# Running maxima over graph neighbours: extras get a sixth row of maxima, emptied and merged once per chunk

### What is the reference?

```python
# x: 8192 x 128 float32; adj: 8192 x 8192 int32 of 0 and 1, about 64 ones per row, diagonal set
# layer 0
vals = max over j with adj[i, j] != 0 of x[j, :]      # per row i and feature
x = layernorm(x + vals)
# layer 1: graph attention
h = x @ W
e = leaky_relu((h @ a_src)[:, None] + (h @ a_dst)[None, :], 0.2)
att = softmax(where(adj > 0, e, -1e9), axis=1); small entries (< 1e-4) set to 0, scaled by the row's count
x = layernorm(x + elu(h + att @ h))
```

### What was edited?

A sixth row of `best` (`best_x`) takes the extras. It is filled with the least float32 at the start of each chunk, behind the merge before. `keep_extra` now waits ahead of its maximum for the extra before it (`x_maxed`), and no longer behind it for its own; it no longer waits for `pair_kept[0]`. The merge at a chunk's end goes over six rows, three and three, and waits for the solo's and the extras' last maxima first. The tile `low_g`, used only ahead of the chunks, now shares `best`'s memory.

```diff
--- before.py
+++ after.py
@@ -28,6 +28,7 @@
 ALPHA = 0.2
 EPS = 1e-5
 FLOOR = -1.0e38
+LEAST = -3.4028234663852886e38
 NO_LOGIT = -1.0e20
 TINY = 1.0e-30
 FAINT = 2.0 ** -60
@@ -86,7 +87,8 @@
         code = sb0("code", [P, 4, BLOCKS, CHUNK], BF16)
         sel_x = sb0("sel_x", [P, BLOCKS, CHUNK], BF16)
         sel_y = sb0("sel_y", [P, CHUNK], BF16)
-        best = sb0("best", [P, BLOCKS, CHUNK], F32)
+        best = sb0("best", [P, BLOCKS + 1, CHUNK], F32)
+        best_x = best[:, BLOCKS, :]
         pen_o = sb0("pen_o", [P, TILES, GCOLS], BF16)
         rank_w = sb0("rank_w", [P, P], BF16)
         cap_k = sb0("cap_k", [P, P + PICKS], F32)
@@ -100,7 +102,7 @@
         word_f = sb0("word_f", [1, 1], F32)
         edge = sb0("edge", [P, 3], F32)
         picks = sb0("picks", [1, 4, 1], I32)
-        low_g = sb0("low_g", [P, GROUPS, F], F32)
+        low_g = best.rearrange("p b c -> p (b c)")[:, 0:GROUPS * F].rearrange("p (g f) -> p g f", f=F)
         low_p = sb0("low_p", [P, F], F32)
         low_c = sb0("low_c", [P, 4], F32)
         gone = sb0("gone", [1, 4, F], F32)
@@ -193,6 +195,7 @@
         x_first = sem("x_first")
         x_gathered = sem("x_gathered")
         x_maxed = sem("x_maxed")
+        x_emptied = sem("x_emptied")
         layer0_done = sem("layer0_done")
         m_xin = [sem("m_xin0"), sem("m_xin1")]
         m_taken = sem("m_taken")
@@ -929,14 +932,13 @@
                 dve.tensor_scalar(sel_x[:, q, :], code[:, slot, q, :], cap_k[:, PICKS:PICKS + 1], 128.0 - PICKS,
                                   ALU.min, ALU.is_equal).then_inc(x_first, 1)
 
-            def keep_extra(nth, b):
+            def keep_extra(nth):
                 dve.wait_ge(x_gathered, nth)
-                dve.wait_ge(pair_kept[0], b + 2)
-                dve.tensor_tensor(best[:, 0, :], best[:, 0, :], ps_x[:, :], ALU.max).then_inc(x_maxed, 1)
-                dve.wait_ge(x_maxed, nth + 1)
+                dve.wait_ge(x_maxed, nth)
+                dve.tensor_tensor(best_x, best_x, ps_x[:, :], ALU.max).then_inc(x_maxed, 1)
                 carry(dve)
 
-            def keep_extras(more, slot, q, b):
+            def keep_extras(more, slot, q):
                 with dve.If(more > 0):
                     rounds = rounds_of(dve, more)
                     base = dve.snap(slots, min_val=1, max_val=MAX_SLOTS)
@@ -947,8 +949,8 @@
                             dve.tensor_scalar(sel_y[:, :], code[:, slot, q, :],
                                               cap_k[:, bass.ds(e + PICKS, 1)], code_k[:, bass.ds(e + PICKS, 1)],
                                               ALU.min, ALU.is_equal).then_inc(x_sel, 1)
-                            keep_extra(base + e - 1, b)
-                    keep_extra(base + rounds - 1, b)
+                            keep_extra(base + e - 1)
+                    keep_extra(base + rounds - 1)
                     dve.reg_add(slots, slots, rounds)
 
             select(0, 0, 1)
@@ -957,6 +959,11 @@
                     m = c * GROUPS + g
                     dve.wait_ge(picks_ready, m + 2)
                     word = read_picks(dve, three_apart[g])
+                    if g == 0:
+                        dve.wait_ge(maxima_kept, c + 1)
+                        dve.memset(best_x, LEAST).then_inc(x_emptied, 1)
+                        dve.wait_ge(x_emptied, c + 1)
+                        carry(dve)
                     for k in range(PICKS):
                         j = g * BLOCKS + k
                         b = c * CU + j
@@ -966,7 +973,7 @@
                                 select_first(three_apart[g], 0)
                         keep_pair(b, j, c, 0)
                         if j > 0:
-                            keep_extras(*late, b)
+                            keep_extras(*late)
                             if k == 0:
                                 dve.sem_inc(groups_done, 1)
                         if k + 2 < PICKS:
@@ -985,12 +992,16 @@
                                 select_first(three_apart[g], k + 1)
                 for p in range(2):
                     dve.wait_ge(pair_kept[p], (c + 1) * CU + 1)
-                dve.tensor_tensor(best[:, 0:2, :], best[:, 0:2, :], best[:, 2:4, :], ALU.max).then_inc(maxima_step, 1)
+                carry(dve)
+                made = dve.snap(slots, min_val=1, max_val=MAX_SLOTS)
+                dve.wait_ge(solo_kept, (c + 1) * CU + 1)
+                carry(dve)
+                dve.wait_ge(x_maxed, made)
+                dve.tensor_tensor(best[:, 0:3, :], best[:, 0:3, :], best[:, 3:6, :], ALU.max).then_inc(maxima_step, 1)
                 dve.wait_ge(maxima_step, 2 * c + 1)
                 dve.tensor_tensor(best[:, 0, :], best[:, 0, :], best[:, 1, :], ALU.max).then_inc(maxima_step, 1)
                 dve.wait_ge(maxima_step, 2 * c + 2)
-                dve.wait_ge(solo_kept, (c + 1) * CU + 1)
-                dve.tensor_tensor(nodes[:, bass.ds(c * CHUNK, CHUNK)], best[:, 0, :], best[:, 4, :], ALU.max
+                dve.tensor_tensor(nodes[:, bass.ds(c * CHUNK, CHUNK)], best[:, 0, :], best[:, 2, :], ALU.max
                                   ).then_inc(maxima_kept, 1)
             dve.wait_ge(maxima_kept, CHUNKS + 1)
             dve.wait_ge(sel_ready, TOTAL * RANKS + 1)
```

### What did one profiled run look like?

How to read it: one execution, slowest core, us unless ns; L and a number is a source line. 1 busy time by engine, 2 the same in 40 slices (tenths; PEclk the granted TensorE clock), 3 DMA queues, 4 the chain that set the end, 5 groups by cost and what they waited for, 6 DMA issues and landing times.

```text
span 6651.0 us, 124560 instructions
## 1 busy us (share of the span) xinstructions
PE 5777.4 (87%) x34535; PEld 3505.1 (53%) x34535; DVE 6073.3 (91%) x7121; ACT 4909.3 (74%) x7996; POOL 5.9 (0%) x35
## 2 busy tenths in 40 slices
PE   4999989999999999999999999995777777777777
PEld 2444434444444444444444444444777777777776
DVE  7999989999999999998999899996999999999997
ACT  6777767767777777776777677674888888888886
POOL 0000000000000000000000000000000000000000
PEclk9999999999999999999999999997888888888888
DMA  3333333333333333333333333332222221222222
GB/s 105 102 96 94 97 86 92 95 90 93 94 93 94 96 94 92 102 99 88 99 94 103 91 93 97 91 93 75 70 70 69 69 69 63 73 66 69 69 66 64
DMA packets 313712, 574.54 MB, mean 86 GB/s; under 512 B 35634, under 2 KB 169542, under 8 KB 312902
## 3 DMA queue, kind: packets, MB, share of 16 engines
q1 hardware_dynamic: 304244, 561.01, 29.8%
q10 hardware_dynamic: 8658, 4.23, 0.3%
HBM read 422.60 MB, written 141.43 MB: 85 GB/s over the span
## 4 chain that ended last, share of the span: by engine, by line
PE 65%; DVE 15%; issue 11%; ACT 5%; DVEq 2%; ACTq 0%; DMA 0%; SPq 0%
PE ps L683 43%; PE ps L829 10%; DVE best L918 6%; PE ps L821 6%; PE ps L666 3%; PE ps L675 3%; DVE best L935 3%; DVE wts L1141 2%; ACT wts L575 2%; ACT wT L595 2%; ACT pen L581 1%; DVEq L261 0%; DVE sel_all L907 0%; DVEq L984 0%; PE ps L782 0%
## 5 line engine op out<-in xcount | busy, mean ns | idle before, releaser
L683 PE MATMUL ps<-sel_all,parts 128*128 128x512 bf16 x15600 | 3778.1, 382 | 127.3 <-DVE best L918 100.6
L918 DVE TENSOR_TENSOR best<-best,ps 128x1024 f32<-128x1024 f32 x2048 | 2482.8, 1218 | 150.3 <-PE ps L683 126.2
L683 PEld LDWEIGHTS ps<-sel_all,parts 128*128 128x128 bf16 x15600 | 1462.4, 98 | 1808.3 <-DVE best L918 260.2
L448 ACT ACTIVATE code<-ps 128x512 bf16<-128x512 f32 x1050 | 623.8, 594 | 1103.7 <-PE ps L675 1005.4
L829 PE MATMUL ps<-hid,wT 128*128 128x128 f32 x8192 | 1086.6, 292 | 43.6 <-ACT wT L595 43.6
L829 PEld LDWEIGHTS ps<-hid,wT 128*128 128x128 f32 x8192 | 1048.8, 209 | 55.4 <-ACT wT L595 55.4
L821 PE MATMUL ps<-identf,wts 128*128 128x128 f32 x4096 | 580.6, 292 | 423.4 <-DVE wts L1141 423.4
L907 DVE TENSOR_SCALAR sel_all<-code,cap_k 128x2560 bf16<-128x2560 bf16 x833 | 735.2, 883 | 59.6 <-DVE best L935 42.9
L821 PEld LDWEIGHTS ps<-identf,wts 128*128 128x128 f32 x4096 | 505.5, 151 | 438.7 <-DVE wts L1141 388.0
L449 ACT ACTIVATE sel_all<-ps,edge 128x512 bf16<-128x512 f32 x1050 | 713.4, 679 | 0.0
L595 ACT ACTIVATE wT<-ps 128x1024 f32<-128x1024 f32 x512 | 518.3, 1028 | 255.9 <-PE ps L829 251.7
(11 more groups left out here) (136 smaller groups left out, 2754.9 us busy)
## 6 DMA issues: line engine op xcount, KB each, us to landing
adj_i<-in_adj SPq DMA_DIRECT2D x848, 317.5 KB, 3.3
pen_scratch<-pen_o SPq DMA_DIRECT2D x844, 158.8 KB, 3.3
pen<-pen_scratch SPq DMA_DIRECT2D x256, 512.0 KB, 4.4
m_x<-in_x SPq DMA_DIRECT2D x16, 256.0 KB, 3.7
dcol<-d_scratch SPq DMA_DIRECT2D x16, 256.0 KB, 3.3
out_x<-x_all SPq DMA_DIRECT2D x4, 1024.0 KB, 7.5
x_all<-in_x ACTq DMA_DIRECT2D x13, 280.0 KB, 4.3
counts<-code SPq DMA_DIRECT2D x209, 5.0 KB
```

The lines of the kernel that those rows point to most:

```text
L448: act.activation(code[:, three_apart[g], q, :], ps_c[:, :], ACT.Copy).then_inc(code_ready, 1)
L683: last = pe.matmul(dst, parts[:, part, blk, :], picked, start=(part == 0), stop=(part == 2))
L918: dve.tensor_tensor(acc, acc, got, ALU.max).then_inc(pair_kept[p], 1)
```

### How long did it take before?

| | |
|---|---|
| time, median of 3 runs | 6652.46 us (6651.33 to 6658.04) |
| profiled execution: its own time, and its span | 6652.77 us, 6651.0 us |
| TensorE matmul, busy | 5777.4 us (87%) |
| VectorE, busy | 6073.3 us (91%) |
| ScalarE, busy | 4909.3 us (74%) |
| chain that ended last, by engine | TensorE 65%, VectorE 15%, issue 11%, ScalarE 5% |

### Faster or slower?

The edit saved 1.3% of the run time.

| | before | after |
|---|---|---|
| time, median | 6654.56 us (4 runs, 6651.33 to 6658.04) | 6564.52 us (4 runs, 6563.01 to 6567.17) |
| profiled execution: its span | 6651.0 us | 6565.4 us |
| VectorE busy | 6073.3 us | 6056.4 us |

The ratio is 0.9866, with a 95% interval from 0.9854 to 0.9879: 90 us or 1.34% faster, more than the whole range of the prediction allowed. VectorE's work hardly changed: what went is time between its instructions. From the last merge into `nodes` to the end it is 2144.3 us before and 2146.8 us after, so all of the gain lies in layer 0. The mean granted clock is 0.95 in both.

What follows compares the result with a forecast made beforehand. The prediction took layer 0 to be bound by TensorE and VectorE, nearly level, with TensorE waiting for VectorE's pairs. It summed 6652 - 55 (waits gone) + 19 (chunk edges) = 6616 us, range 6575 to 6655.

Steps and rivals of the forecast that it cites:

- What bounds the stage: Layer 0: TensorE and VectorE nearly level, both nine tenths; TensorE lost 100.6 us waiting for VectorE to empty PSUM pairs.
- Which waits go: Around layer 0's extras: VectorE's wait behind each for its write's report, and the wait in front for the pair.
- How much VectorE sits through: At the extras: 57.2 us idle behind them plus an estimated 25 us in front, up to 82 us less.
- How much of it reaches the end: Layer 0: only what makes TensorE wait counts; two thirds of VectorE's saving, 55 us, was taken.
- The edges: Chunk starts: wider first merge adds 0.54 us, emptying row 5 about 0.7 us; 1.2 us in 16 chunks, 19 us.
- The way to the other side: Idle time after extras is slack, the edges' 19 us paid in full: about 6670 us; slower by over 0.2%: 0.08.

### Why was the prediction right in direction and wrong in size?

**The main cause.** VectorE used to stand still behind each extra maximum until its write was reported, although the selection or pair that came next didn't touch the row, and the queue instructions behind the wait ran only then. With that wait alone put back behind the extra, the changed kernel took 6640.46 us instead of 6564.52: 76 us. The wait in front of the extra, for a pair whose rows it no longer touches, is the smaller part: put back alone it cost 39 us (6603.18 us), and on top of the first 28 us. The two together are worth 104 us (6668.27 us with both). Against that stand 14 us that this last kernel, which keeps the sixth row, takes more than the kernel before, and that leaves the measured 90 us.

**What bounds the stage: right.** The prediction had VectorE and TensorE nearly level in layer 0, with TensorE waiting for VectorE's pairs. Those waits went from 100.6 to 26.5 us.

**Which waits go: right.** The prediction named both, and put the one behind the extra first. The traces and runs bear out both.

**How much VectorE sits through: the step that failed.** The prediction said "So VectorE has up to 82 us less to sit through". It took 57.2 us of idle time behind the extras from the profile and an estimate of 25 us in front. From the instruction starts, the mean gap behind an extra went from 0.292 us of standing still to an overlap of 0.082 us before a selection (204 places) and from 0.304 us to an overlap of 0.082 us before a pair (47 places): 95 us. In front of 202 extras a gap of 0.034 us became an overlap of 0.083 us, 24 us, as estimated. The 49 gaps between extras of the same block shrank by 5 us in all (54.9 to 49.6 us). That is 124 us, not 82.

Two things were missed behind the extras. 17 us of the idle time there stood in another entry. The profile puts a wait down to the semaphore that came last, and 53 of the selection's waits went to ScalarE:

```profile
L907 DVE TENSOR_SCALAR sel_all<-code,cap_k 128x2560 bf16<-128x2560 bf16 x833 | 735.2, 883 | 59.6 <-DVE best L935 42.9 <-ACT code L448 16.7
```

All 59.6 us lie behind extras, and all of it went with the change: ScalarE wasn't what held them. The other 21 us are overlap: an idle row counts only the standing still, and the 0.08 us by which an instruction can start early are in no idle row, though they can be read from two starts in the timeline.

The page "VectorE: DVE Perf Modes" of the Trainium skill, section "The DRAIN you can't avoid", has a chain of copies taking the same time with a semaphore after each as with one at the end. Here a wait that stands on the next instruction itself made it start 0.12 us later than without (in front of 202 extras), and the wait behind an extra, with queue instructions behind it, about 0.38 us; the measurement decides.

**How much of it reaches the end: too low.** The prediction took two thirds, since 100.6 us of TensorE's waits seemed to be all there was to win. 104 of 124 us reached the time, 84% (80% by the steps inside chunks). The 100.6 us are no ceiling. The profile draws a matmul as 0.382 us long while TensorE starts one each 0.215 us (12 span 2.75 us: eleven starts and one length), so a stall is about 0.382 - 0.215 = 0.17 us longer than its idle time, and short ones don't show at all. The weight loads are drawn short (98 ns) and show them:

```profile
2000.66 2.75 PE L683 MATMUL ps<-sel_all,parts 128*128 128x512 bf16 x12
...
L683 PEld LDWEIGHTS ps<-sel_all,parts 128*128 128x128 bf16 x15600 | 1462.4, 98 | 1808.3 <-DVE best L918 260.2
...
L686 PEld LDWEIGHTS ps<-sel_all,parts 128*128 128x128 bf16 x15600 | 1470.7, 98 | 1717.2 <-DVE best L921 141.5
```

The 260.2 us before are 423 waits and the 141.5 us after 302. Less the 0.215 - 0.098 = 0.117 us that lie between two loads at full pace anyway, that is an estimate of 211 us of stalls before and 106 us after: 105 us less, near what the steps inside chunks lost (4233.6 to 4134.8 us, 99 us).

**The edges: near, in part by luck.** The prediction charged 19 us in 16 chunks: 0.54 us each for the wider merge and 0.7 for the emptying. The kernel with both waits put back, which keeps the sixth row, took 14 us more than the kernel before. Leaving out the emptying alone gave 11.3 us, 0.7 us an edge, as predicted for it, though VectorE spent 0.48 us in it and 0.60 us waiting for its report at the edge looked at. The merge took 0.54 us more there, as reckoned, but without the emptying an edge took 10.97 us, less than before the change (11.35 us), so its share of the time isn't shown apart from other differences between edges, which stay open.

Added up from the traces: 99 us went inside chunks, 15 edges took 0.54 us more each, 8 us, and the start and the end of the trace 5 us more. That is 86 us, the difference of the two profiled spans (6651.0 and 6565.4 us); the medians are 90 us apart.

**The way to the other side** (the idle time is slack, 6670 us) did not come: the waits were on the path. But that figure is what the sixth row would have cost without the waits' going, 6668 us.

### What carries over to other kernels?

A wait for an engine's own last result belongs just in front of the instruction that next touches that data, not behind the one that made it. Behind each extra it cost 76 us; ahead of the next extra no idle time is put down to it. A private row was one way to move it, worth little more than a later check on the shared row (6571.72 us against 6564.52). Price such a wait from start to start, with and without it: all idle time behind the extras was 74 of 95 us, and the entries under the extra's own name only 57. Keep the queue's bookkeeping out from behind a wait that can be long: the same three queue instructions cost 50 us more behind the wait for TensorE's gather (6622.16 us) than at a place where the queue was not held (6571.72 us).

### What did the runs show of the hardware that was not expected?

- VectorE starts an instruction about 0.08 us before the one in front has reported its end, where no report is awaited. Where the next instruction itself awaits the report, it starts 0.034 us after that end (in front of 202 extras). The page "Perfetto Trace Analysis" of the Trainium skill, section "DVE / Act Engine Instruction", has the shown end of a VectorE instruction as the moment when its writes are acknowledged and the semaphore update is pushed; starts after the end where the report is awaited, and ahead of it where it isn't, agree with that.
- A wait in VectorE's queue holds the queue instructions behind it too. With two or three of them between the awaited report and the next instruction, this one started 0.256 to 0.331 us after the report's instruction had ended; with an increment and a register copy between a late gather's report and the pair, 0.242 us after the report against 0.024 us.
- An edge of a chunk, where each engine's loop starts again, holds TensorE for 2.8 to 4.9 us and VectorE for 3.3 to 4.9 us with nothing to wait for in the profile, in the kernels before and after. TensorE's granted clock then stands at the lower level for a while, at 14 of the 15 edges of the changed kernel. Why the engines stand still there was not tried. In the changed kernel, a stretch inside a chunk and one behind the edge (after the engines' busy times: granted clock, DMA share, GB/s):

```profile
1990.00:1995.00 5.00, 4.78 (x25) 2.20 (x25) 5.00 (x7) 3.94 (x7) 0.00 (x0) 1.00 0.37 101
2002.80:2008.00 5.20, 5.20 (x16) 2.18 (x17) 1.51 (x3) 1.93 (x3) 0.00 (x0) 0.50 0.24 46
```

  1.00 is 2.4 GHz and 0.50 is 1.2 GHz; the 12 gathers there take 5.33 us, against 2.75 us inside a chunk. In the kernel before, at the same chunk's edge, they took 4.45 us.
- The edges differ by up to 2 us between kernels whose code differs elsewhere (10.22 to 12.31 us). What sets that was not tried, and about 6 us of what the wait in front of the extra cost hang on it.
